# A residual kept centred beside its mean through layer 2's norms, and all query heads of layer 0 masked on VectorE

## The chip, the cores and the metric

One Trainium2 chip; the kernel runs on 8 of its cores, one batch element of 128 tokens by 128 features on each, with no traffic between cores. The metric is the device time in microseconds of the slowest core.

## The reference

Four transformer layers one after the other on x (8, 128, 128), all conditioned on a vector per batch element. Layers 0, 2 and 3 have an attention with 16 heads of 8 features and an MLP of 512; layer 1 is a linear attention. What matters for this change is the norms of layer 2 and the residual between them:

```
def _layernorm(x, w, b):
    mu = jnp.mean(x, axis=-1, keepdims=True)
    var = jnp.var(x, axis=-1, keepdims=True)
    return (x - mu) * jax.lax.rsqrt(var + EPS) * w + b      # EPS 1e-5
...
# end of layer 1
x = x + gate_msa * (silu(h) @ out_W + out_b)
# layer 2
xn = _modulate(_layernorm(x, ln1_w, ln1_b), shift_a, scale_a)
x = x + (attention(xn) @ wo + bo)
xn = _modulate(_layernorm(x, ln2_w, ln2_b), shift_f, scale_f)
x = x + (gelu(xn @ w1 + b1) @ w2 + b2)
```

Layer 3 has norms without a mean: x divided by its root mean square.

## The kernel before

All of a core's data fits one tile: tokens or features on the 128 partitions, 128 on the free axis. There are no loops over data; every engine has its program written out by hand, in order, and semaphores join them. The order on each engine is the order of the code, so an instruction that waits holds all behind it. All weights come in eleven loads (LOADS, in the order of use) that SyncE issues in the first 11 us.

The residual is summed in one bank of PSUM (STREAM): `add_x` multiplies x by the identity into it, a product with the bias follows, then the projection, whose end counts up sum_done. ScalarE copies the sum back to SBUF (`copy_x`, line 406) for the next sum. Eight norms are named by layer and place: 0a, 0m, 1a, 1s, 2a, 2m, 3a, 3m.

Norms 2a and 2m go like this. VectorE takes statistics of the sum (`statistics`, lines 483 and 486), and subtracts the mean (`centre`, line 501, for 2m from ScalarE's copy). ScalarE takes the root by a logarithm and an exponential (`root`, 413 and 415), under the table set natural_log_exp_and_others. TensorE turns the centred x (`centred_turn`, 698), and turns the root spread over the columns (`spread_root`, 704). VectorE scales the one (`modulate`, 512 or 514) and multiplies by the other into hT (524), from which the layer's products start. For 2m the scale is multiplied into the up-projection's weights by GpSimd (353).

Norms 3a and 3m need no mean: ScalarE squares the sum in PSUM and adds up the squares in one instruction (401, with a read of the accumulator), GpSimd raises them to the power -1/2 (`root`, 303), and x is turned uncentred.

In mlp(2) TensorE turns x and the root, then runs `add_x("down", 2)` (residual and bias) and a product for layer 3's values, and only then waits for hT and starts the up-projection.

In each attention K and Q are masked so that four heads at a time can be multiplied in one strip of 32 rows: K by VectorE (k_round, 547), Q by VectorE for heads 0 to 2 (q_heads, 553) and by ScalarE for head 3 (370). ScalarE also copies K (373), V (381) and in layer 0 a gate (383). TensorE multiplies first k_round by q_round into banks 0 to 3, from which VectorE takes maxima (556), then k_plain by q_heads into banks 4 to 7, to which it adds the negated maxima (`shift`, 16 products); in layer 0 the second set runs in the order of groups 0, 1, 3, 2, the last behind the gate copy. ScalarE then takes the exponentials (390), and sums and values follow.

At the end of layer 1, VectorE multiplies the weights o1 by the condition, which TensorE has spread over a bank (line 955, c_spread), into w_out1 (633).

Of the kernel before, what the change touches and what calls it, by code (L numbers as in the profile page):

```python
# [16 lines left out]
T, D = 128, 128  # L17
# [13 lines left out]
TINY = 1e-15  # L31

# [7 lines left out]
    (("cond1", 2 * D), ("q1", D), ("k1", D), ("v1", D), ("o1", D)),  # L40
# [15 lines left out]
ACT_HEADS = (3,)  # L56
DVE_HEADS = (0, 1, 2)
# [3 lines left out]
ACT_ROOTS = ("0m", "1a", "2a", "2m")  # L61
# [27 lines left out]
def build(nc, x_in, vec_in, mask_in, const_in, w_in, out):  # L89
    with ExitStack() as ctx:  # L90
# [20 lines left out]
        x = x_and_tiny[:, 0:D]  # L111
        x_biased = sb("x_biased", [T, D])
# [20 lines left out]
        w_out1 = sb("w_out1", [128, D])  # L133
# [59 lines left out]
        tiny_made = sem("tiny_made")  # L193
# [17 lines left out]
        diag_down0_ready, c_spread = sem("diag_down0_ready"), sem("c_spread")  # L211
# [53 lines left out]

        def vcol(name, i=0):
            at = VCOL[name].start + i
            return vec[:, at:at + 1]
# [22 lines left out]
        def _(pool):  # L291
# [3 lines left out]
            def root(which):  # L295

                if which[0] == "3":
                    pool.wait_ge(sum_sq_ready, ("3a", "3m").index(which) + 1)
# [14 lines left out]
            def modulation(which, scale, shift, g, b):  # L313
# [13 lines left out]
            nc.gpsimd.memset(x_and_tiny[:, D:], TINY).then_inc(tiny_made, 1)  # L327
            pool.wait_ge(vec_loaded, 16)
# [7 lines left out]
            nc.gpsimd.tensor_tensor(w_out0[:, :], wcol("o0"), gate_row[:, :], ALU.mult).then_inc(w_out0_ready, 1)  # L336
            pool.wait_ge(max_q_ready, 1)
# [15 lines left out]
            nc.gpsimd.tensor_scalar(w_up2[:, :, :].rearrange("p c d -> p (c d)"), w[:, WCOL["up2"]], mod_a[:, n:n + 1], None, ALU.mult)\  # L353
                .then_inc(w_up2_ready, 1)
            root("3a")
# [5 lines left out]
        def _(act):  # L361
            act.dma_start(vec[:, :], vec_in).then_inc(vec_loaded, 16)

            def attention(layer):
# [3 lines left out]
                for i in ACT_HEADS:  # L368
                    head = const[:, CCOL["of_head_scaled"].start + i:CCOL["of_head_scaled"].start + i + 1]
                    last = nc.scalar.activation(q_heads[:, i, :], bank(Q_BANK[layer]), ACT.Copy, scale=head)  # L370
                last.then_inc(q_heads_ready[1], 1)
# [25 lines left out]
            def copy_x(kind, layer, norm):  # L397

                if norm[0] == "3":
                    act.wait_ge(sum_done, sum_no(kind, layer))  # L400
                    nc.scalar.activation(square[:, :], bank(STREAM, D + 1), ACT.Square, accum_out=sum_sq[:, :]).then_inc(sum_sq_ready, 1)  # L401
                elif norm in ("1a", "2a"):
                    act.wait_ge(xhat_ready, norm_no(norm))
                else:
                    act.wait_ge(stats_read, norm_no(norm))
                nc.scalar.activation(x[:, :], bank(STREAM), ACT.Copy).then_inc(x_ready, 1)  # L406
# [50 lines left out]
            root("2m")  # L457
# [12 lines left out]
        def _(dve):  # L470
# [27 lines left out]
            def centre(which, src):  # L498

                dve.wait_ge(var_ready, norm_no(which))  # L500
                nc.vector.tensor_scalar(xhat[:, :], src, mv[:, 0:1], None, ALU.subtract).then_inc(xhat_ready, 1)  # L501

            def modulate(which):
                n = NORMS.index(which)
                if which in SPREAD:
# [5 lines left out]
                    if which == "2m":  # L511
                        nc.vector.tensor_copy(xa[:, :], tokens).then_inc(xa_ready, 1)
                    else:
                        nc.vector.tensor_scalar(xa[:, :], tokens, scale, None, ALU.mult).then_inc(xa_ready, 1)  # L514
                    if which in ("2a", "2m"):
                        dve.wait_ge(xa_ready, SPREAD.index(which) + 1)
                        dve.wait_ge(turned, norm_no(which))
                    else:
                        dve.wait_ge(turned, norm_no(which))
                        dve.wait_ge(xa_ready, SPREAD.index(which) + 1)  # L520
# [19 lines left out]
            def attention(layer):  # L540
# [8 lines left out]
                n = len(DVE_HEADS)  # L549
                q = bank(7).rearrange("p (o t) -> p o t", o=1).broadcast_to([D, n, T])  # L550
                at = CCOL["of_head_scaled"].start + DVE_HEADS[0]
                heads = const[:, at:at + n].rearrange("p (i o) -> p i o", o=1).broadcast_to([D, n, T])
                nc.vector.tensor_tensor(q_heads[:, DVE_HEADS[0]:DVE_HEADS[0] + n, :], q, heads, ALU.mult).then_inc(q_heads_ready[0], 1)
# [120 lines left out]
        def _(pe):  # L674
# [31 lines left out]
            def add_x(kind, layer):  # L706
                n = sum_no(kind, layer)
                if n > 1:
                    pe.wait_ge(x_ready, n - 1)
                if (kind, layer) in (("down", 2), ("out", 3)):  # L710
# [7 lines left out]
                elif (kind, layer) == ("out", 1):  # L718
                    pass
                elif n > 1:  # L720
# [6 lines left out]
            def attention(layer):  # L727
# [17 lines left out]
                elif layer == 2:  # L745
# [3 lines left out]
                    for c in range(FC):  # L749
                        if c == FC - 1:  # L750
                            pe.wait_ge(xhat_ready, norm_no("2a"))
                            centred_turn("2a", xhat[:, :])
# [41 lines left out]
                for g in range(NR):  # L794
                    if g == Q_BANK[layer]:
                        pe.wait_ge(q_heads_ready[1], a + 1)
# [4 lines left out]
                pe.wait_ge(q_heads_ready[1], a + 1)  # L801
# [41 lines left out]
                for g in range(NR):  # L843
                    shift(g)
# [15 lines left out]
                mm(bank(STREAM), att[:, :], w_out0[:, :] if layer == 0 else wcol(f"o{layer}"), start=False).then_inc(sum_done, 1)  # L860
# [10 lines left out]
            def mlp(layer):  # L871
# [12 lines left out]
                else:  # L884
                    for c in range(FC):
                        mm(bank(c), ident, up2_cols[:, c:c + 1].broadcast_to([128, T]), stop=False)
                    pe.wait_ge(xhat_ready, norm_no("2m"))
                    centred_turn("2m", xhat[:, :])
# [38 lines left out]
            centred_turn("1a", xhat[:, :])  # L927
# [27 lines left out]
            mm(bank(2), vcol("c").broadcast_to([128, T]), ident).then_inc(c_spread, 1)  # L955
# [4 lines left out]
            per_column(STREAM, bias_o1[:, :], start=False)  # L960
# [17 lines left out]
            mm(bank(STREAM), hs[:, :], w_out1[:, :], start=False).then_inc(sum_done, 1)  # L978
# [117 lines left out]
```

## Time and profile before

| | us |
|---|---|
| Median of 3 timed runs | 61.22 (61.02 to 61.38) |
| Profiled execution | 61.45 |
| its span, slowest core | 59.6 (the cores 58.7 to 59.6) |
| TensorE matmuls busy | 55.9 (94%) |
| TensorE weight loads busy | 46.0 (77%) |
| ScalarE busy | 31.6 (53%) |
| VectorE busy | 27.0 (45%) |
| GpSimd busy | 10.3 (17%) |

The span is from the first to the last instruction of a core in the profiled execution; 1.85 us lie outside it. A float32 product of 128 by 128 is two passes, each with a weight load (PEld) and a matmul (PE), at about 0.11 us a pass; the records of a pass are longer than that because passes overlap. In a timeline equal instructions are merged, and the time of a merged row runs from the first start to the last end.

### The profile page before, as it was taken

The page shows a single profiled execution, that of the slowest core. Times are in us where ns is not written, and L with a number is a line of the kernel's source. Part 1 is how long each engine was busy: PE and PEld are TensorE (multiplying, and loading weights), DVE is VectorE, ACT ScalarE, POOL GpSimd, SP SyncE. Part 2 cuts the span into 40 slices and gives each one's busy share as a digit, 9 for nine tenths or more (in the row PEclk, how much of TensorE's full clock was granted, in tenths as well). Part 3 has the DMA queues.
Part 4 walks back from the last instruction along what each step waited for, and adds up shares of the span by engine and source line. Part 5 has one row for each costly group of instructions (what it writes and reads, how often), then busy time and mean ns, then how long its engine had stood idle before and what let it go on. Part 6 is the DMA issues. An engine that isn't in the chain of part 4 may idle for free.

```text
span 59.6 us, 1405 instructions; the slowest of 8 cores (58.7 to 59.6 us)
## 1 busy us (share of the span) xinstructions
PE 55.9 (94%) x557; PEld 46.0 (77%) x557; DVE 27.0 (45%) x81; ACT 31.6 (53%) x76; POOL 10.3 (17%) x32
## 2 busy tenths in 40 slices
PE   4997999999999999999999999999999999999940
PEld 1325874998999999998885699979786499899930
DVE  0042579601682655660669930461048960112820
ACT  2684270763669904806905195198576097386400
POOL 3435003200000003757000730000210000050000
PEclk9999999999999999999999999999999999999999
DMA  0849298999999200000000000000000000000001
GB/s 0 107 93 262 50 203 134 246 276 315 284 342 348 94 10 0 0 11 5 0 0 5 0 0 11 0 0 0 0 0 0 0 0 11 0 0 0 0 0 44
DMA packets 2342, 4.25 MB, mean 71 GB/s; under 512 B 416, under 2 KB 1184, under 8 KB 2336
## 3 DMA queue, kind: packets, MB, share of 16 engines
q1 hardware_dynamic: 2160, 4.14, 26.1%
q8 instruction: 4, 0.07, 0.4%
q10 hardware_dynamic: 144, 0.03, 0.2%
q14 instruction: 2, 0.02, 0.1%
q0 software_dynamic: 32, 0.00, 0.0%
HBM read 4.10 MB, written 0.07 MB: 70 GB/s over the span
## 4 chain that ended last, share of the span: by engine, by line
PE 83%; DMA 6%; DVE 4%; issue 1%; SPq 1%; ACT 0%
PE psum L676 78%; DMA w<-weights 6%; PE psum L698 2%; PE psum L693 1%; DVE k_round L547 1%; DVE xhat L501 1%; DVE bn L483 1%; PE psum L704 1%; SPq L278 1%; DVE x_out L671 0%; ACT x_and_tiny L406 0%; DVE mv L486 0%
## 5 line engine op out<-in xcount | busy, mean ns | idle before, releaser
L676 PEld LDWEIGHTS psum<-ident_r,neg_max 128*128 128x128 f32 x48 | 5.8, 189 | 2.4 <-DVE neg_max L556 1.5
L556 DVE TENSOR_REDUCE neg_max<-psum 128x4 fp32r<-128x512 f32 x12 | 7.5, 685 | 0.5 <-PE psum L676 0.3
L676 PE MATMUL psum<-hT,w 128*128 128x128 f32 x46 | 6.8, 286 | 0.0
L676 PE MATMUL psum<-ident_r,neg_max 128*128 128x128 f32 x48 | 6.4, 281 | 0.0
L676 PEld LDWEIGHTS psum<-hT,w 128*128 128x128 f32 x46 | 5.7, 191 | 0.6 <-DVE hT L529 0.2
L390 ACT ACTIVATE probsT<-psum 128x512 f32<-128x512 f32 x8 | 4.2, 601 | 3.7 <-PE psum L676 3.7
L676 PE MATMUL psum<-const-bfloat16-1.0 128*128 128x512 bf16 x10 | 4.4, 601 | 0.8 <-PEq L1090 0.8
L564 DVE TENSOR_TENSOR att<-psum,inv_sums 128x128 f32<-128x128 f32 x3 | 0.9, 292 | 8.2 <-PE psum L676 5.4
L303 POOL TENSOR_TENSOR rstd<-sum_sq,minus_half 128x1 f32<-128x1 f32 x2 | 1.1, 560 | 17.5 <-ACT square L401 17.5
L676 PE MATMUL psum<-cnd,w 128*128 128x128 f32 x24 | 3.9, 274 | 0.0
L676 PE MATMUL psum<-probsT,const 128*32 128x128 f32 x96 | 3.8, 276 | 0.0
L676 PE MATMUL psum<-probsT,v_pad 128*32 128x128 f32 x96 | 3.7, 273 | 0.0
L676 PE MATMUL psum<-q_heads,k_plain 32*128 32x512 f32 x24 | 3.6, 637 | 0.0
L676 PEld LDWEIGHTS psum<-sil,w 128*128 128x128 f32 x16 | 2.6, 228 | 1.2 <-issue 1.2
L676 PEld LDWEIGHTS psum<-cnd,w 128*128 128x128 f32 x24 | 3.4, 193 | 0.1
L676 PE MATMUL psum<-vec,const 128*128 128x128 f32 x22 | 3.4, 274 | 0.0
L676 PE MATMUL psum<-sil,w 128*128 128x128 f32 (+1 forms) x16 | 3.1, 313 | 0.3 <-DMA w<-weights 0.3
L388 ACT ACTIVATE probsT<-psum,mask_bias 128x512 f32<-128x512 f32 x4 | 2.4, 689 | 1.8 <-PE psum L676 1.8
L676 PEld LDWEIGHTS psum<-const-bfloat16-1.0 128*128 128x128 bf16 x10 | 1.3, 134 | 2.7 <-issue 2.7
L514 DVE TENSOR_SCALAR xa<-psum,mod_a 128x128 f32<-128x128 f32 x3 | 1.1, 351 | 4.7 <-PE psum L698 4.7
L676 PE MATMUL psum<-const,vec 128*128 128x128 f32 x16 | 3.1, 287 | 0.0
L406 ACT ACTIVATE x_and_tiny<-psum 128x128 f32<-128x128 f32 x6 | 1.6, 268 | 2.6 <-DVE bn L483 2.6
(155 smaller groups left out, 116.7 us busy)
## 6 DMA issues: line engine op xcount, KB each, us to landing
w<-weights SPq DMA_DIRECT2D x3, 512.0 KB, 8.7
w<-weights SPq DMA_DIRECT2D x3, 256.0 KB, 5.2
w<-weights SPq DMA_DIRECT2D x2, 384.0 KB, 8.9
w<-weights SPq DMA_DIRECT2D x1, 320.0 KB, 4.8
w<-weights SPq DMA_DIRECT2D x1, 192.0 KB, 4.2
const<-constants SPq DMA_DIRECT2D x1, 136.0 KB, 2.6
w<-weights SPq DMA_DIRECT2D x1, 128.0 KB, 3.8
const<-constants SPq DMA_DIRECT2D x1, 68.0 KB, 3.7
```

The lines of the kernel that those rows point to most:

```text
L278: sp.dma_start(x[:, :], x_in).then_inc(x_loaded, 16)
L303: nc.gpsimd.tensor_tensor(rstd[:, :], of[:, :], minus_half[:, :], ALU.pow).then_inc(rstd_ready, 1)
L388: last = nc.scalar.activation(dst, bank(4 + g, BANK), ACT.Exp, bias=mask_bias[:, :])
L390: last = nc.scalar.activation(dst, bank(4 + g, BANK), ACT.Exp)
L406: nc.scalar.activation(x[:, :], bank(STREAM), ACT.Copy).then_inc(x_ready, 1)
L483: nc.vector.bn_stats(bn[:, :], src).then_inc(stats_read, 1)
L501: nc.vector.tensor_scalar(xhat[:, :], src, mv[:, 0:1], None, ALU.subtract).then_inc(xhat_ready, 1)
L514: nc.vector.tensor_scalar(xa[:, :], tokens, scale, None, ALU.mult).then_inc(xa_ready, 1)
L556: nc.vector.tensor_reduce(neg_max[:, g * NI:(g + 1) * NI], bank(g, BANK).rearrange("p (i k) -> p i k", i=NI), AX.X, ALU.max, negate=True). ...
L564: nc.vector.tensor_tensor(att[:, :], bank(1), inv_sums[:, :], ALU.mult).then_inc(att_ready, 1)
L676: return nc.tensor.matmul(out, lhsT, rhs, start=start, stop=stop)
L698: nc.tensor.transpose(bank(b, at=at), src, ident).then_inc(centred, 1)
```

## The change

x stays in SBUF as x_c, 130 columns wide: 128 centred, one with the constant sqrt(D EPS), one with the mean. It holds for the sums behind layer 1 and behind layer 2's attention. To keep the sum centred, everything that is added to it is multiplied by a centring matrix (identity minus 1/D, a column of zeros, a column of 1/D), loaded as one more item of load 5: the bias products take it as their right side, and the output weights of layers 1 and 2 are multiplied by it on TensorE (w_out1, w_out2) and copied by VectorE. The sum of squares of columns 0 to 128 is then D (var + EPS), so 2a and 2m are taken the way of 3a and 3m: Square on ScalarE, power on GpSimd, turn of x_c. VectorE's statistics and centring and ScalarE's logarithm and exponential for 2a and 2m fall away. The missing factor sqrt(D) is multiplied in with the scale of 2a and with the up-projection's weights of 2m.

The full residual is needed again by the sum behind layer 2's MLP: GpSimd adds the mean to the centred columns (x_full), and TensorE's `add_x("down", 2)` waits for it.

In layer 0 VectorE masks all four query heads and ScalarE none.

```diff
-ACT_HEADS = (3,)
-DVE_HEADS = (0, 1, 2)
+ACT_HEADS = {0: (), 2: (3,), 3: (3,)}
+DVE_HEADS = {0: 4, 2: 3, 3: 3}
-ACT_ROOTS = ("0m", "1a", "2a", "2m")
+ACT_ROOTS = ("0m", "1a")
+SQUARED = ("2a", "2m", "3a", "3m")
...
 # GpSimd
+            nc.gpsimd.memset(x_c[:, D:D + 1], EPS_ROW).then_inc(eps_col_made, 1)
...
             nc.gpsimd.tensor_tensor(w_out0[:, :], wcol("o0"), gate_row[:, :], ALU.mult).then_inc(w_out0_ready, 1)
+            wait_weights(pool, "centre")
+            nc.gpsimd.tensor_scalar(c_centre[:, :], centre_w, vcol("c"), None, ALU.mult).then_inc(c_centre_ready, 1)
...
+            root("2a")
             wait_weights(pool, "up2")
             pool.wait_ge(max_ready, NR * ATTENTIONS.index(2) + 1)
...
+            root("2m")
+            pool.wait_ge(x_ready, sum_no("out", 2))
+            nc.gpsimd.tensor_scalar(x[:, :], x_c[:, 0:D], x_c[:, D + 1:AUG], None, ALU.add).then_inc(x_full, 1)
             root("3a")
...
 # ScalarE, copy_x
+                if norm == "1a":
+                    nc.scalar.activation(x_c[:, D + 1:AUG], mv[:, 0:1], ACT.Copy).then_inc(x_ready, 1)
+                    return
+                if norm in SQUARED:
                     act.wait_ge(sum_done, sum_no(kind, layer))
                     nc.scalar.activation(square[:, :], bank(STREAM, D + 1), ACT.Square, accum_out=sum_sq[:, :]).then_inc(sum_sq_ready, 1)
...
+                if norm in ("2a", "2m"):
+                    nc.scalar.activation(x_c[:, :], bank(STREAM, AUG), ACT.Copy).then_inc(x_ready, 1)
...
 # ScalarE, end of layer 1
+            copy_x("out", 1, "2a")
             table("natural_log_exp_and_others")
-            root("2a")
-            copy_x("out", 1, "2a")
             attention(2)
             copy_x("out", 2, "2m")
-            root("2m")
...
 # VectorE
+                if layer == 2:
+                    dve.wait_ge(w_out2_done, 1)
+                    nc.vector.tensor_copy(w_out2[:, :], bank(0, AUG)).then_inc(w_out2_ready, 1)
...
-            dve.wait_ge(c_spread, 1)
-            wait_weights(dve, "o1")
-            nc.vector.tensor_tensor(w_out1[:, :], wcol("o1"), bank(2), ALU.mult).then_inc(w_out1_ready, 1)
+            dve.wait_ge(w_out1_done, 1)
+            nc.vector.tensor_copy(w_out1[:, :], bank(2, AUG)).then_inc(w_out1_ready, 1)
...
-            dve.wait_ge(sum_done, sum_no("out", 1))
-            statistics("2a", bank(STREAM))
-            centre("2a", bank(STREAM))
...
-            dve.wait_ge(sum_done, sum_no("out", 2))
-            statistics("2m", bank(STREAM))
-            dve.wait_ge(x_ready, sum_no("out", 2))
-            centre("2m", x[:, :])
...
 # TensorE, add_x
+                if (kind, layer) == ("down", 2):
+                    pe.wait_ge(x_full, 1)
...
+                    mm(bank(STREAM, AUG), ident, x_c[:, :], stop=False)
...
+                    mm(bank(STREAM, AUG), vcol("bo2").broadcast_to([128, T]), centre_w, start=False, stop=False)
...
 # TensorE, attention(2)
                 for g in range(NR):
+                    if (layer, g) == (2, NR - 1):
+                        mm(bank(0, AUG), wcol("o2"), centre_w).then_inc(w_out2_done, 1)
                     shift(g)
...
+                    pe.wait_ge(w_out2_ready, 1)
+                    mm(bank(STREAM, AUG), att[:, :], w_out2[:, :], start=False).then_inc(sum_done, 1)
...
 # TensorE, layer 1
-            mm(bank(2), vcol("c").broadcast_to([128, T]), ident).then_inc(c_spread, 1)
+            pe.wait_ge(c_centre_ready, 1)
+            mm(bank(2, AUG), wcol("o1"), c_centre[:, :]).then_inc(w_out1_done, 1)
...
-            per_column(STREAM, bias_o1[:, :], start=False)
+            mm(bank(STREAM, AUG), bias_o1[:, :].broadcast_to([128, T]), centre_w, start=False, stop=False)
```

## Rows read from the trace of the kernel before

**Rows 1.** The page: clock by slice, and the chain that ended last by engine.
```profile
PEclk9999999999999999999999999999999999999999
...
PE 83%; DMA 6%; DVE 4%; issue 1%; SPq 1%; ACT 0%
```

**Rows 2.** The chain in order of time: start us, us, what.
```profile
28.41 0.31 DVE bn L483
...
38.36 0.31 DVE bn L483
```

**Rows 3.** Timeline, layer 0: start us, us, engine line op names shapes, [idle before <-releaser].
```profile
7.62 0.69 DVE L547 TENSOR_TENSOR k_round<-psum,const 128x512 fp32r<-128x512 f32 x1 [0.58 <-PE psum L676]
...
8.23 0.55 DVE L553 TENSOR_TENSOR q_heads<-psum,const 128x384 f32<-128x384 f32 x1
...
8.69 0.28 ACT L383 ACTIVATE gate_a<-psum 128x128 f32<-128x128 f32 x1
...
10.13 1.87 PEld L676 LDWEIGHTS psum<-ident_r,neg_max 128*128 128x128 f32 x16 [0.76 <-issue]
```

**Rows 4.** Timeline, end of layer 1 and norm 2a.
```profile
27.85 1.28 ACT L451 ACT_TABLE_LOAD   x1
...
28.15 0.29 POOL L349 TENSOR_SCALAR mod_a<-cnd,vec 128x1 f32<-128x1 f32 x1
...
29.76 0.29 PE L704 MATMUL psum<-const,rstd 128*128 128x128 f32 x1
...
30.16 0.29 DVE L524 TENSOR_TENSOR hT<-psum,xa 128x128 f32<-128x128 f32 x1
...
31.25 0.28 ACT L367 ACTIVATE q_round<-psum 128x128 fp32r<-128x128 f32 x1 [1.41 <-PE psum L676]
```

**Rows 5.** Timeline, layer 2's attention, the last two from narrow windows.
```profile
32.29 1.14 PE L676 MATMUL psum<-q_heads,k_plain 32*128 32x512 f32 x8
...
33.36 2.02 PEld L676 LDWEIGHTS psum<-ident_r,neg_max 128*128 128x128 f32 x16 [0.76 <-DVE neg_max L556]
...
34.36 0.41 PEld L676 LDWEIGHTS psum<-ident_r,neg_max 128*128 128x128 f32 x3
...
34.85 0.18 PEld L676 LDWEIGHTS psum<-ident_r,neg_max 128*128 128x128 f32 x1
```

**Rows 6.** Timeline, norm 2m.
```profile
39.56 0.30 PEld L676 LDWEIGHTS psum<-x_and_tiny,const 128*128 128x128 f32 x2
...
40.38 0.97 PEld L676 LDWEIGHTS psum<-hT,w_up 128*128 128x128 f32 x8
```

**Rows 7.** Timeline, norms 3a (42.49 on) and 3m (52.84 on).
```profile
42.49 0.28 ACT L401 ACTIVATE square<-psum 128x129 f32<-128x129 f32 x1 [0.64 <-PE psum L676]
...
42.76 0.27 ACT L406 ACTIVATE x_and_tiny<-psum 128x128 f32<-128x128 f32 x1
42.94 0.57 POOL L303 TENSOR_TENSOR rstd<-sum_sq,minus_half 128x1 f32<-128x1 f32 x1 [8.17 <-ACT square L401]
...
43.56 0.13 PEld L704 LDWEIGHTS psum<-const,rstd 128*128 128x128 f32 x1
...
52.84 0.55 POOL L303 TENSOR_TENSOR rstd<-sum_sq,minus_half 128x1 f32<-128x1 f32 x1 [9.34 <-ACT square L401]
...
53.37 0.45 POOL L358 TENSOR_TENSOR x_biased<-x_and_tiny,rows 128x128 f32<-128x128 f32 x1
...
53.96 0.29 DVE L522 SCALAR_TENSOR_TENSOR hT<-psum,xa 128x128 f32<-128x128 f32 x1 [0.20 <-PE psum L704]
```

**Rows 8.** Groups by line on GpSimd: names shapes xcount | busy us, mean ns | idle.
```profile
L353 POOL TENSOR_SCALAR w_up<-w,mod_a 128x512 f32<-128x512 f32 x1 | 1.6, 1584 | 4.7 <-DVE neg_max L556 4.7
...
L316 POOL TENSOR_SCALAR mod_a<-cnd,vec 128x1 f32<-128x1 f32 x3 | 0.8, 265 | 0.6 <-DVE cnd L538 0.6
...
L325 POOL MEMSET v_pad<- 128x512 f32 x1 | 0.5, 524 | 0.4 <-DVE xhat L496 0.4
...
L358 POOL TENSOR_TENSOR x_biased<-x_and_tiny,rows 128x128 f32<-128x128 f32 x1 | 0.5, 453 | 0.0
```

More of the change, by code:

```diff
@@ L31 @@
 TINY = 1e-15
+EPS_ROW = (D * EPS) ** 0.5
+AUG = D + 2
 LOADS = [
@@ L192, in build @@
         half_made, ones_made, ident_r_made = sem("half_made"), sem("ones_made"), sem("ident_r_made")
-        tiny_made = sem("tiny_made")
+        tiny_made, eps_col_made, x_full = sem("tiny_made"), sem("eps_col_made"), sem("x_full")
+        c_centre_ready = sem("c_centre_ready")
+        w_out2_done, w_out2_ready = sem("w_out2_done"), sem("w_out2_ready")
         v_zeroed, eps_made = sem("v_zeroed"), sem("eps_made")
@@ L295, in root @@
             def root(which):
-                if which[0] == "3":
-                    pool.wait_ge(sum_sq_ready, ("3a", "3m").index(which) + 1)
+                if which in SQUARED:
+                    pool.wait_ge(sum_sq_ready, SQUARED.index(which) + 1)
                     of = sum_sq
@@ L367, in attention @@
                 nc.scalar.activation(q_round[:, :], bank(Q_BANK[layer]), ACT.Copy, scale=SCALE).then_inc(q_round_ready, 1)
-                for i in ACT_HEADS:
+                for i in ACT_HEADS[layer]:
                     head = const[:, CCOL["of_head_scaled"].start + i:CCOL["of_head_scaled"].start + i + 1]
-                    last = nc.scalar.activation(q_heads[:, i, :], bank(Q_BANK[layer]), ACT.Copy, scale=head)
-                last.then_inc(q_heads_ready[1], 1)
+                    nc.scalar.activation(q_heads[:, i, :], bank(Q_BANK[layer]), ACT.Copy, scale=head).then_inc(q_heads_ready[1], 1)
                 act.wait_ge(k_round_ready, a + 1)
@@ L500, in centre @@
                 dve.wait_ge(var_ready, norm_no(which))
[L501 removed]
+                nc.vector.tensor_scalar(x_c[:, 0:D], src, mv[:, 0:1], None, ALU.subtract).then_inc(xhat_ready, 1)
             def modulate(which):
@@ L512, in modulate @@
                         nc.vector.tensor_copy(xa[:, :], tokens).then_inc(xa_ready, 1)
+                    elif which == "2a":
+                        nc.vector.tensor_scalar(xa[:, :], tokens, scale, float(D) ** 0.5, ALU.mult, ALU.mult).then_inc(xa_ready, 1)
                     else:
                         nc.vector.tensor_scalar(xa[:, :], tokens, scale, None, ALU.mult).then_inc(xa_ready, 1)
[L515 to L520, printed above, removed]
+                    dve.wait_ge(turned, norm_no(which))
+                    dve.wait_ge(xa_ready, SPREAD.index(which) + 1)
                     if which[0] == "3":
@@ L548, in attention @@
                 dve.wait_ge(q_again, a + 1)
-                n = len(DVE_HEADS)
+                n = DVE_HEADS[layer]
                 q = bank(7).rearrange("p (o t) -> p o t", o=1).broadcast_to([D, n, T])
-                at = CCOL["of_head_scaled"].start + DVE_HEADS[0]
+                at = CCOL["of_head_scaled"].start
                 heads = const[:, at:at + n].rearrange("p (i o) -> p i o", o=1).broadcast_to([D, n, T])
-                nc.vector.tensor_tensor(q_heads[:, DVE_HEADS[0]:DVE_HEADS[0] + n, :], q, heads, ALU.mult).then_inc(q_heads_ready[0], 1)
+                nc.vector.tensor_tensor(q_heads[:, 0:n, :], q, heads, ALU.mult).then_inc(q_heads_ready[0], 1)
                 for g in range(NR):
@@ L707, in add_x @@
                 n = sum_no(kind, layer)
-                if n > 1:
+                if (kind, layer) == ("down", 2):
+                    pe.wait_ge(x_full, 1)
+                elif n > 1:
                     pe.wait_ge(x_ready, n - 1)
-                if (kind, layer) in (("down", 2), ("out", 3)):
+                if layer in (1, 2) and kind == "out":
+                    pe.wait_ge(eps_col_made, 1)
+                    mm(bank(STREAM, AUG), ident, x_c[:, :], stop=False)
+                elif (kind, layer) in (("down", 2), ("out", 3)):
                     pe.wait_ge(tiny_made, 1)
@@ L719, in add_x @@
                     pass
+                elif (kind, layer) == ("out", 2):
+                    mm(bank(STREAM, AUG), vcol("bo2").broadcast_to([128, T]), centre_w, start=False, stop=False)
                 elif n > 1:
@@ L750, in attention @@
                         if c == FC - 1:
-                            pe.wait_ge(xhat_ready, norm_no("2a"))
-                            centred_turn("2a", xhat[:, :])
+                            pe.wait_ge(x_ready, sum_no("out", 1))
+                            centred_turn("2a", x_c[:, 0:D])
                         m = NORMS.index("2m")
@@ L800, in attention @@
                 pe.wait_ge(q_heads_ready[0], a + 1)
-                pe.wait_ge(q_heads_ready[1], a + 1)
+                if ACT_HEADS[layer]:
+                    pe.wait_ge(q_heads_ready[1], a)
                 pe.wait_ge(k_ready, a + 1)
@@ L859, in attention @@
                     pe.wait_ge(w_out0_ready, 1)
-                mm(bank(STREAM), att[:, :], w_out0[:, :] if layer == 0 else wcol(f"o{layer}"), start=False).then_inc(sum_done, 1)
+                if layer == 2:
+                    pe.wait_ge(w_out2_ready, 1)
+                    mm(bank(STREAM, AUG), att[:, :], w_out2[:, :], start=False).then_inc(sum_done, 1)
+                else:
+                    mm(bank(STREAM), att[:, :], w_out0[:, :] if layer == 0 else wcol("o3"), start=False).then_inc(sum_done, 1)
             def condition(b, at, name, halves=(0, 1), last=False):
@@ L886, in mlp @@
                         mm(bank(c), ident, up2_cols[:, c:c + 1].broadcast_to([128, T]), stop=False)
-                    pe.wait_ge(xhat_ready, norm_no("2m"))
-                    centred_turn("2m", xhat[:, :])
+                    pe.wait_ge(x_ready, sum_no("out", 2))
+                    centred_turn("2m", x_c[:, 0:D])
                     spread_root("2m")
@@ L977, in _ @@
             pe.wait_ge(w_out1_ready, 1)
-            mm(bank(STREAM), hs[:, :], w_out1[:, :], start=False).then_inc(sum_done, 1)
+            mm(bank(STREAM, AUG), hs[:, :], w_out1[:, :], start=False).then_inc(sum_done, 1)
             attention(2)
```

27 lines of the change are left out of this document (15 added, 12 removed).

## The prediction

> **What bounds the kernel now.** I read the chain of waits first: 83% of the span is TensorE, the rest short visits to other engines, and the granted clock is full in every slice [rows 1]. So a change counts only where TensorE stands still for another engine, or where it gets more passes. The chain in order of time shows two such stops that this change is about, the norms of layer 2 (2a and 2m); each begins with VectorE's statistics as soon as the sum is there, at 28.41 and 38.36 [rows 2]. Then I read the timelines of four places: the four-head mask of layer 0, norm 2a, the shifts of layer 2's attention, norm 2m, and beside them norms 3a and 3m, which already work with one sum of squares and so price the new form.
>
> **Part 1: layer 0's head mask.** ScalarE loses its one head. Nothing behind it moves up: its k copy waits for VectorE's k_round, which ends at 8.31 (7.62 + 0.69), and the v copy and the gate copy (8.69 to 8.97) follow [rows 3]. VectorE's mask grows from 384 to 512 columns. k_round has that size and takes 0.69 against 0.55, so the mask ends at 8.92 instead of 8.78, and three of TensorE's four groups start 0.14 later, at 8.98. The fourth waits for the gate copy, which did not move; it is the last of its block, and the first shift comes behind it at 10.13. In layer 2, where all four groups start together at 32.29, the first shift comes 1.07 later, at 33.36 [rows 3, 5]; 8.98 + 1.07 = 10.05 is still before 10.13. The cost has the ends -0.08 (the three groups were the limit in part) and +0.14 (they push the fourth in full); I take 0, since by both bounds the first shift can stay at 10.13.
>
> **Part 2: norm 2a, out of layer 1.** Now it takes 1.75 from the statistics (28.41) to the product hT (30.16) [rows 2, 4]. After the change ScalarE squares at 28.41 and copies x 0.27 later, GpSimd's power starts 0.45 after the square and takes 0.57, and the load of its transpose comes 0.05 behind it, 1.07 after the square (3a: 42.49, 42.76, 42.94, 43.56) [rows 7]. On 2a's clock the copy ends at 28.95 and x is turned from 29.0 on and scaled by 29.8; the power runs from 28.86 to 29.42, the load comes at 29.48, the transpose takes its 0.29 (29.76 now) [rows 4] and ends by 29.80, and hT starts at about 29.84. Saved: 0.32. GpSimd is free from 28.44 (28.15 + 0.29). The table load that stood at 27.85 moves behind the copy, 28.98 to 30.26, and its next user, q_round, comes at 31.25 - 0.32 = 30.93: hidden, by 0.67 [rows 4]. The low end is from 3m, where hT starts 1.12 after the power (52.84 to 53.96) [rows 7] and not 0.98 as in my sum, because TensorE is busy with gate shifts ahead of the root's transpose: 0.18 saved. 2a has only one short product there; I take 0.31, range 0.18 to 0.33.
>
> **Part 3: the products with 130 columns.** Forming o1 times the centred condition takes the place of one two-pass product and one VectorE multiply by others as long. GpSimd's 130-column product for it sits in its long idle stretch before layer 1's query maximum. The projection of o2 is new: two passes, 0.22, ahead of the last group of shifts in layer 2. TensorE waits there for the last max: of the loads from 34.36 on, three stand at a pitch of 0.11, so the slot behind them is 34.70, and the next load comes at 34.85 [rows 5]. 0.15 of the 0.22 is covered and 0.07 stays; the exponentials and sums behind follow at once, so it reaches the end. If the cover were gone it would be 0.22. VectorE copies the result while it waits for the attention's values. Columns 129 and 130 of a pass of 0.11 are under 2 ns; for a dozen passes 0.01 to 0.02. Part 3: +0.08. The load with the centring matrix grows by 65 KB, so the loads behind it land a little later; TensorE waits for none of them now, so I put it at 0.
>
> **Part 4: norm 2m, and the wait that the change adds.** Now the up-projection starts at 40.38, 2.02 after the statistics; TensorE fills the time with the residual, bias and v3 products, six loads from 39.56 on, which at 0.11 each end at 40.22, and then waits for hT [rows 6]. With the sum of squares the steps of part 2 give: copy done 38.90, root's load 39.43, hT from 39.79 to 40.08 (0.29 as at 30.16), up-projection at 40.13: 0.25 saved.
> But the residual that those products read is no longer what ScalarE copied. GpSimd must add the mean back (x_full), after its power for this norm, and TensorE waits for it in order: behind that wait stand the residual passes, the bias, v3, and then all of the up-projection. The power starts at 38.36 + 0.45 = 38.81; GpSimd's next instruction starts 0.52 after it (52.84 to 53.37) [rows 7], so x_full starts at 39.33. No row shows its length. GpSimd's tensor_scalar takes 0.265 with one column and 1.584 with 512 [rows 8], 2.58 ns per column, which makes 0.265 + 127 x 2.58 ns = 0.59 for 128. A two-input operation of this very size takes 0.453. Half of the 512-column row is 0.79, and its quarter 0.40. I take 0.59, as the operation and its pointer operand are the same. Then x_full ends at 39.92, the first residual load is at 39.97, and six loads later (0.66) the up-projection starts at 40.63 against 40.38: the gain of 0.25 has become a loss of 0.25. By 0.40 it is 40.44 (+0.06), by the two-input row 40.49 (+0.11), by 0.79 it is 40.83 (+0.45).
> The GPSIMD Engine Reference of the Trainium skill, section Engine selection, says that one-input operations run at roughly line rate there. The row of 1.584 for 512 columns speaks against it; what such a rate would give is rival 1.
> The gelus and everything after them follow the up-projection as before, their table load being done by 40.3.
>
> **The sum.** 0 - 0.31 + 0.08 + 0.25 = +0.02 us. On the profiled execution (span 59.6, time 61.45, so 1.85 outside the span) that is 61.47; the three timed runs have a median of 61.22, 0.23 below that execution, so I forecast 61.24. What a measurement can tell from no change is about 0.5%, 0.3 us.
>
> **Rival 1: a short x_full.** If GpSimd's tensor_scalar ran at the rate of its memset (0.524 for 512 columns, 1.02 ns each at most) [rows 8], x_full would take 0.265 + 0.13 = 0.39, the up-projection would start at 40.43, part 4 would cost 0.05 instead of 0.25, and the total would be -0.18: 61.0. For it: the memset row. Against it: the only wide tensor_scalar. Chance 0.20, most of it still within 0.5%.
>
> **Rival 2: x_full decides for the worse.** TensorE stands in order behind it, so each 0.1 us of x_full is 0.1 us of the kernel. From 0.88 us (0.59 + 0.29) on, the kernel is measurably slower; at 0.95, six tenths of the 512-column row, it is 61.6. For it: that row as the nearest of the kind, and that VectorE scales and multiplies at the same time. Against: the 0.453 of a two-input operation. Chance 0.12.
>
> **Rival 3: the norms give what they save.** If the residual products do not hold the up-projection, the total is -0.31 + 0.08 - 0.25 = -0.48: 60.7. Against it: even with 0.40 for x_full TensorE is the last to arrive. Chance 0.05.
>
> **Rival 4: the squaring needs another function table.** In 3a and 3m it runs under the gelu and the exponential tables; in 2a it would run under silu's. A load of 1.28 [rows 4] ahead of it would give 61.24 + 1.28 = 62.5. The code writes its table loads out and has none there. Chance 0.03.
>
> **How the numbers follow.** The forecast case has 0.60. Faster by over 0.5%: rival 3 with 0.05, a third of rival 1 with 0.07, and 0.04 from the low ends of part 1 and of part 4's bounds together. That is 0.16. Slower: rivals 2 and 4 with 0.15, and 0.03 from parts 1 and 2 at their high ends (+0.14, +0.13) together: 0.18. The rest, 0.66, is no change. The range takes in rival 1 whole with 0.1 below it for part 1, and above the forecast the high ends of parts 1 and 2: 60.9 to 61.55.
>
> **What would show it.** Right: VectorE has no statistics at 28.4 and 38.4; hT of 2a starts 1.4 to 1.5 after its square; GpSimd shows x_full for 0.5 to 0.65 right behind the power, and TensorE's residual load names it as releaser, after 0.4 to 0.5 of idle time behind the root's transpose; the up-projection starts 2.2 to 2.3 after the sum. Layer 0's first shift stays at 10.1. It is wrong if x_full differs much from 0.59, if 2a's root comes later after its square than 3a's did, or if layer 0's first shift moves past 10.2.

## The result and the profile after

| | before | after |
|---|---|---|
| Timed runs, median | 61.22 us (61.02 to 61.38) | 61.74 us (61.72 to 61.91) |
| Profiled execution | 61.45 us | 61.74 us |
| From layer 0's k_round to the start of x_out, median of eight cores | 49.73 us | 50.30 us |

The change costs 0.9%: ratio 1.0094, 95% interval 1.0072 to 1.0117. Some executions of these kernels come out some per cent longer whatever the edit; ratios and intervals here and below leave them out, medians and ranges in microseconds include them. The third row leaves out the start, where the landing of the first loads scatters by some tenths of a microsecond between cores. It grows by 0.56 us, close to the 0.52 between the medians, and it can be cut at instructions that both kernels have. Medians over the eight cores, in us:

| stretch | before | after | differs by | forecast |
|---|---|---|---|---|
| k_round to layer 0's first shift | 2.503 | 2.504 | 0 | 0 (part 1) |
| then to layer 1's silu (hs) | 17.25 | 17.26 | +0.02 | +0.01 to 0.02 (part 3) |
| hs to hT of 2a | 2.784 | 2.921 | **+0.14** | **-0.31** (part 2) |
| first to last exponential of layer 2 | 1.492 | 1.564 | +0.07 | +0.07 (part 3) |
| layer 2's att to hT of 2m | 2.549 | 2.292 | -0.26 | -0.25 (part 4) |
| hT of 2m to the first gelu | 0.870 | 1.459 | +0.59 | +0.50 (part 4) |

The rest is equal to 0.01. First layer 0 in the timeline of after, slowest core, to be set beside [rows 3] (columns here and below: start, time, engine, line, operation, tiles, idle time before and what ended it):

```profile
7.36 0.69 DVE L563 TENSOR_TENSOR k_round<-psum,const 128x512 fp32r<-128x512 f32 x1 [0.58 <-PE psum L687]
7.97 0.68 DVE L569 TENSOR_TENSOR q_heads<-psum,const 128x512 f32<-128x512 f32 x1
8.42 0.27 ACT L399 ACTIVATE gate_a<-psum 128x128 f32<-128x128 f32 x1
...
9.86 0.52 PEld L687 LDWEIGHTS psum<-ident_r,neg_max 128*128 128x128 f32 x4 [0.76 <-issue]
```

k_round starts 0.26 earlier than in [rows 3], and the first shift 0.27 earlier (9.86 against 10.13): VectorE's longer mask pushes nothing. Norm 2a, beside [rows 4] and with the steps of 3a in [rows 7]:

```profile
28.18 0.28 ACT L420 ACTIVATE square<-psum 128x129 f32<-128x129 f32 x1 [0.58 <-PE psum L687]
28.44 0.27 ACT L424 ACTIVATE x_c<-psum 128x130 f32<-128x130 f32 x1
28.63 0.57 POOL L313 TENSOR_TENSOR rstd<-sum_sq,minus_half 128x1 f32<-128x1 f32 x1 [0.42 <-ACT square L420]
28.73 1.28 ACT L472 ACT_TABLE_LOAD   x1
...
29.18 0.35 DVE L532 TENSOR_SCALAR xa<-psum,mod_a 128x128 f32<-128x128 f32 x1 [0.62 <-PE psum L709]
29.25 0.13 PEld L715 LDWEIGHTS psum<-const,rstd 128*128 128x128 f32 x1
...
30.07 0.29 DVE L540 TENSOR_TENSOR hT<-psum,xa 128x128 f32<-128x128 f32 x1 [0.54 <-PE psum L715]
```

Every step up to the root's load keeps its place: 0.26, 0.45 and 1.07 after the square, as forecast. Then hT, due 1.43 after the square, starts at 1.89. The chain of waits of the same stretch (start, time, what) shows the hole:

```profile
29.18 0.36 DVE xa L532
29.54 0.03 issue
29.57 0.02 DVEq L536
29.59 0.47 issue
30.07 0.30 DVE hT L540
```

L536 is VectorE's wait for the turned root. It passes at 29.59, the other operand has been ready since 29.54, and hT starts 0.47 later. "issue" is time in which the engine waited for nothing that the profile shows. The same hole is there on every core, and no other instruction of VectorE, ScalarE or GpSimd in either trace has one of its size, apart from GpSimd's DMA issue in the start of both kernels (at 1.2 us, 0.59 behind what released it). Norm 2m, beside [rows 6]:

```profile
38.34 0.28 ACT L420 ACTIVATE square<-psum 128x129 f32<-128x129 f32 x1 [0.98 <-PE psum L687]
...
38.78 0.55 POOL L313 TENSOR_TENSOR rstd<-sum_sq,minus_half 128x1 f32<-128x1 f32 x1 [5.00 <-ACT square L420]
...
39.33 0.64 POOL L371 TENSOR_SCALAR x_and_tiny<-x_c 128x128 f32<-128x128 f32 x1
...
39.39 0.13 PEld L715 LDWEIGHTS psum<-const,rstd 128*128 128x128 f32 x1 [0.33 <-POOL rstd L313]
...
39.75 0.29 DVE L540 TENSOR_TENSOR hT<-psum,xa 128x128 f32<-128x128 f32 x1
40.02 0.30 PEld L687 LDWEIGHTS psum<-x_and_tiny,const 128*128 128x128 f32 x2 [0.49 <-POOL x_and_tiny L371]
...
40.68 0.64 PEld L687 LDWEIGHTS psum<-hT,w_up 128*128 128x128 f32 x5
```

hT is there at 40.04, but TensorE stands behind GpSimd's x_full (the row of 0.64) until 40.02, and the up-projection starts at 40.68, 2.35 after the square. It was 2.02 after the sum [rows 6].

### The profile page after: what moved, and what is told of

Same layout as the page of the kernel before. It is cut to its first block, busy times and chain, and to the rows that moved or that the text cites. A ratio compares the mean times of both kernels' runs of the same rounds, so it can differ in the third digit from the quotient of the medians.

```text
span 60.0 us, 1409 instructions; the slowest of 8 cores (59.1 to 60.0 us)
## 1 busy us (share of the span) xinstructions
PE 55.8 (93%) x559; PEld 45.9 (77%) x559; DVE 25.9 (43%) x76; ACT 31.1 (52%) x75; POOL 11.9 (20%) x37
## 4 chain that ended last, share of the span: by engine, by line
PE 86%; DVE 5%; POOL 2%; issue 2%; ACT 1%; DVEq 0%
PE psum L687 83%; DVE k_round L563 2%; PE psum L709 1%; PE psum L704 1%; POOL x_and_tiny L371 1%; DVE q_heads L569 1%; POOL rstd L313 1%; ACT square L420 1%; DVE xa L532 1%; PE psum L715 1%; DVE hT L540 1%; DVE x_out L682 0%; DVEq L536 0%
## 5 line engine op out<-in xcount | busy, mean ns | idle before, releaser
L313 POOL TENSOR_TENSOR rstd<-sum_sq,minus_half 128x1 f32<-128x1 f32 x4 | 2.2, 559 | 18.1 <-ACT square L420 18.1
L687 PEld LDWEIGHTS psum<-vec,const 128*128 128x128 f32 x22 | 3.0, 194 | 0.0
L687 PEld LDWEIGHTS psum<-probsT,v_pad 128*32 128x32 f32 x96 | 2.7, 110 | 0.0
L420 ACT ACTIVATE square<-psum 128x129 f32<-128x129 f32 x4 | 1.1, 279 | 3.1 <-PE psum L687 3.1
```

Source lines behind the costliest of these rows:

```text
L687: return nc.tensor.matmul(out, lhsT, rhs, start=start, stop=stop)
```

## The experiments

Theory A for the hole in 2a: VectorE's instruction stream (the sequence of its instructions as they are fetched and issued) has a break at a fixed place, counted in instructions, where the next one comes late, and hT has come to stand right behind it. Theory B: it belongs to the scaling with two operands or to the order of hT's waits. A third, theory C, was that VectorE reads the root's bank while TensorE writes others. The edit `pad` puts k one-column memsets on VectorE in layer 0, where it waits for the attention's values; all other instructions keep their order and only shift by k places.

```diff
+                if layer == 0:
+                    for i in range(k):
+                        nc.vector.memset(pad[:, i:i + 1], 0.0)
                 if layer == 3:
                     dve.wait_ge(inv_ready, a + 1)
```

**After with four and with eight memsets.**

> The changed kernel with four one-column memsets on VectorE in layer 0's attention, where it waits for the values. What is to be told apart is the 0.47 us between the last release of hT in norm 2a (29.59 on core 4) and its start (30.07). Theory A: VectorE's instruction stream pauses for about 0.47 us at one place of the program, counted in its own instructions; with four more ahead of it the place moves four instructions earlier, into the idle time ahead of late_cols, and costs nothing there. Then hT of 2a starts about 1.45 after its square instead of 1.89, and the time falls by 0.43, to about 61.3. Theory B (the scaling with two operands, or the order of its waits, holds hT up): no change, 61.7. Theory C (reading the root's bank while TensorE writes others): no change, 61.7.

> As the run before with eight memsets. Theory A: the pause moves eight instructions earlier than in the changed kernel, into the statistics of norm 1s (the addition of epsilon behind the aggregation), where the root on GpSimd waits for it; hT of 2a starts early again, but hs of layer 1 comes 0.3 to 0.45 later, and the total lies within 0.15 of the changed kernel, 61.6 to 61.75. Theories B and C: no change anywhere, 61.7.

Measured: 61.37 us with four (ratio to before 1.0016, 1.0000 to 1.0031) and 61.41 with eight (1.0016, 0.9994 to 1.0038). Adding instructions has made the kernel faster, by 0.37 and 0.33 us between the medians, and in the ratio to before from 1.0094 to 1.0016. The timeline of after with four memsets, on core 4:

```profile
27.89 0.28 ACT L421 ACTIVATE square<-psum 128x129 f32<-128x129 f32 x1 [0.58 <-PE psum L691]
...
28.89 0.35 DVE L533 TENSOR_SCALAR xa<-psum,mod_a 128x128 f32<-128x128 f32 x1 [0.62 <-PE psum L713]
28.96 0.13 PEld L719 LDWEIGHTS psum<-const,rstd 128*128 128x128 f32 x1
...
29.35 0.29 DVE L541 TENSOR_TENSOR hT<-psum,xa 128x128 f32<-128x128 f32 x1
```

hT starts 1.46 after the square, and the root's load still stands at 1.07. The stretch from hs to hT of 2a is 2.495 in both, 0.43 below after and 0.29 below before. The first half of theory A holds; theories B and C had forecast no change. With eight memsets I had expected a new hole further back, and there was none.

**After with the scale and the waits of 2a as before.** The scale takes one operand; the factor sqrt(D) of 2a is left out.

```diff
-nc.vector.tensor_scalar(xa[:, :], tokens, scale, float(D) ** 0.5, ALU.mult, ALU.mult).then_inc(xa_ready, 1)
+nc.vector.tensor_scalar(xa[:, :], tokens, scale, None, ALU.mult).then_inc(xa_ready, 1)
-                    dve.wait_ge(turned, norm_no(which))
                     dve.wait_ge(xa_ready, SPREAD.index(which) + 1)
+                    dve.wait_ge(turned, norm_no(which))
```

> The changed kernel with the scaling of 2a by one operand, as before the change (the factor sqrt(D) of the first norm is left out, so its numbers are smaller), and hT's two waits in the order of before. Theory B: hT of 2a starts about 1.45 after its square and the time falls to about 61.3. Theories A and C: hT stays at 1.89 and the time at 61.7.

Measured: 61.77 us, ratio 1.0076 (1.0061 to 1.0091). The hole is where it was, on core 4:

```profile
27.66 0.28 ACT L420 ACTIVATE square<-psum 128x129 f32<-128x129 f32 x1 [0.58 <-PE psum L689]
...
29.58 0.29 DVE L542 TENSOR_TENSOR hT<-psum,xa 128x128 f32<-128x128 f32 x1 [0.57 <-PE psum L717]
```

1.92 after the square. Theory B falls. The other order of the waits makes things slightly worse (hs to hT of 2a 2.968 instead of 2.921, and att to hT of 2m 2.362 instead of 2.292), and it shows one thing more: the wait that stands alone ahead of hT is now the one for xa, passed at 29.12 on this core, and hT starts 0.46 behind that. The hole follows the separate wait, whichever semaphore it is for.

**Before with four memsets.**

> The kernel before with the same four memsets. Theory A: before the change the pause stood where VectorE waits for GpSimd's root of 1s and cost nothing; four more instructions move it ahead of that, into the statistics of 1s, and hs and all behind it come 0.2 to 0.45 later: 61.4 to 61.65. Theories B and C, and the memsets being free where they stand: no change, 61.2.

Measured: 61.19 us, ratio 0.9994 (0.9976 to 1.0012), no stretch changed. I had expected 61.4 to 61.65. With the run of eight this was the second miss of theory A as it stood, and both were of one kind: it said that the break costs time wherever an engine waits for what stands behind it, and it does not.

The trace has two further things. It has a record of its own for each wait that stands alone (where an instruction waits for more than one semaphore, only the last wait is part of it); counted below are all of VectorE's records, these waits included.
**After with one memset.**

> The kernel after with one memset of one column on VectorE in layer 0's attention, where four stood in the first run of this kind. Theory A, made exact from the instruction fetches of the four runs before: VectorE's instruction stream has a break ahead of the 60th instruction of its records (in the kernel after, ahead of hT of norm 2a, right behind a stand-alone wait). The fetching of instructions runs ahead of the execution until it meets a stand-alone wait; at the break it stops for 0.47 us. That costs time only where the break stands closely behind a stand-alone wait that is released last. With one memset the break stands ahead of that wait instead of behind it, so the stop passes while VectorE waits: hT of 2a starts 1.44 to 1.50 us after the square, 61.3 us, and the 8 KB instruction fetch that came 0.66 after hT's start comes about 1.6 us earlier, 1.15 us behind the release of the stand-alone wait at line 528. Rival C, that the memsets act by their time or number: one has a quarter of the effect of four, hT 1.8 after the square, 61.65 us.

VectorE's rows in the timeline of this kernel on core 4:

```profile
27.97 0.16 DVE L663 TENSOR_TENSOR late_cols<-psum,vec 128x2 f32<-128x2 f32 x1 [1.68 <-PE psum L691]
28.75 0.35 DVE L533 TENSOR_SCALAR xa<-psum,mod_a 128x128 f32<-128x128 f32 x1 [0.62 <-PE psum L713]
29.21 0.29 DVE L541 TENSOR_TENSOR hT<-psum,xa 128x128 f32<-128x128 f32 x1
```

hT starts 0.46 after xa (0.89 in after), and hs to hT takes 2.494: one memset does all that four do. The hole is no matter of how much is added, only of which instruction follows the wait. The fetch now comes 8.6 us behind hT of 1a. Here is what moved through the DMA engines in 40 slices of 0.1 us, from 28 us on in after and from 27 us on in this kernel, both on core 4:

```profile
GB/s 0 0 0 0 0 0 0 0 0 0 0 0 0 0 0 0 0 0 0 0 0 0 0 0 0 0 0 82 0 0 0 0 0 0 0 0 0 0 0 0
```

```profile
GB/s 0 0 0 0 0 0 0 0 0 0 0 0 0 0 0 0 0 0 0 0 0 82 0 0 0 0 0 0 0 0 0 0 0 0 0 0 0 0 0 0
```

The fetch is at 30.7 in after, 1.1 behind the release of the wait at L536 (29.59), and at 29.1 here, 1.1 behind the stand-alone wait that follows late_cols (27.97 + 0.02). The times, 61.59 to 63.06 us (ratio 1.0044, 0.9989 to 1.0099), are too wide to judge by; here and in the three runs that follow it is the trace that is read.

**After with four memsets right behind hT of 2a.**

> The kernel after with four memsets of one column on VectorE directly behind hT of norm 2a instead of in layer 0. Theory A: what stands behind the break cannot move it: hT of 2a starts 1.89 us after the square as in the kernel after, 61.75 us (up to 61.85 if the memsets delay anything behind). Rival C, that any four more instructions help, or that the length of the whole stream decides: 61.3 us.

Measured: 61.93 us, ratio 1.0084 (1.0044 to 1.0124). The hole stays, on core 4:

```profile
28.02 0.28 ACT L421 ACTIVATE square<-psum 128x129 f32<-128x129 f32 x1 [0.58 <-PE psum L690]
...
29.89 0.29 DVE L541 TENSOR_TENSOR hT<-psum,xa 128x128 f32<-128x128 f32 x1 [0.52 <-PE psum L718]
```

1.87 after the square. What stands behind the break does not count, nor does the number of instructions in all.

**After, and before, with fourteen memsets.** This puts the break right behind another stand-alone wait, the one for k_inv in layer 1.

> The kernel after with fourteen memsets of one column in layer 0's attention. Theory A: the break now stands ahead of layer 1's context product, closely behind a stand-alone wait of VectorE for its own k_inv. That wait ends 0.19 us before the product starts today, so the stop of 0.47 leaves the product about 0.28 to 0.30 us late; hT of 2a comes 1.44 to 1.50 after its square; all in all 61.6 us (61.35 of the first run with four memsets, and 0.25 to 0.3 more). Rival C, that enough memsets simply remove the stop: context at its old distance from hT of 1a (2.75 us), 61.35 us. If the fourteen memsets themselves delay layer 0's attention, the stretch from its first gelu back shows it.

> The kernel before with the same fourteen memsets. Theory A: the break exists in the kernel before as well and is hidden there; fourteen memsets put it ahead of the context product, which starts 3.03 to 3.06 us after hT of 1a instead of 2.75: 61.5 us, slower than before by 0.25 to 0.3 though nothing of the change is in it. Rival C or any theory by which the stop belongs to the change: 61.2 us, context at 2.75.

VectorE on core 3, first the kernel before as it was, then before with fourteen memsets, then after with fourteen:

```profile
20.66 0.29 DVE L524 TENSOR_TENSOR hT<-psum,xa 128x128 f32<-128x128 f32 x1
...
23.41 0.35 DVE L624 SCALAR_TENSOR_TENSOR context<-psum,k_inv,const 128x128 f32<-128x128 f32 x1 [0.23 <-PE psum L676]
```

```profile
21.12 0.29 DVE L525 TENSOR_TENSOR hT<-psum,xa 128x128 f32<-128x128 f32 x1
...
24.16 0.35 DVE L628 SCALAR_TENSOR_TENSOR context<-psum,k_inv,const 128x128 f32<-128x128 f32 x1 [0.52 <-PE psum L680]
```

```profile
21.26 0.29 DVE L541 TENSOR_TENSOR hT<-psum,xa 128x128 f32<-128x128 f32 x1
...
24.30 0.35 DVE L647 SCALAR_TENSOR_TENSOR context<-psum,k_inv,const 128x128 f32<-128x128 f32 x1 [0.52 <-PE psum L691]
```

From hT of 1a to the context product: 2.75, 3.04 and 3.04 us. The 0.29 appears in both kernels at the instruction and of the size that theory A named, and it stays to the end: the stretch from k_round to x_out is 50.03 in before with fourteen (49.73 without) and 50.17 in after with fourteen (49.87 with one, 49.86 with four). The time of after with fourteen is 62.09 us, ratio 1.0096 (1.0036 to 1.0157). The times of before with fourteen (61.67 to 63.44 us) give no usable ratio, but all eight cores of its profile show the 0.29. So the break belongs to neither kernel's arithmetic: before has it too, and had it hidden.

**Without x_full.** Base is after with four memsets. GpSimd's addition of the mean is dropped; TensorE adds the centred columns, and the mean as a broadcast column.

```diff
-            pool.wait_ge(x_ready, sum_no("out", 2))
-            nc.gpsimd.tensor_scalar(x[:, :], x_c[:, 0:D], x_c[:, D + 1:AUG], None, ALU.add).then_inc(x_full, 1)
...
                     centred_turn("2m", x_c[:, 0:D])
+                    mm(bank(STREAM, D + 1), ident, x_c[:, 0:D + 1], stop=False)
                     spread_root("2m")
-                    add_x("down", 2)
+                    mm(bank(STREAM), ident, x_c[:, D + 1:AUG].broadcast_to([T, D]), start=False, stop=False)
+                    per_column(STREAM, vcol("bdown2"), start=False)
```

> The first run's kernel (after with four memsets) without GpSimd's x_full: TensorE adds the centred columns (two passes) between the turn of x and the root's product, and the mean as one broadcast column by the identity (two passes) behind it; then bias, v3 and the up-projection as before. If the wait for x_full is what part 4 lost: the residual needs only ScalarE's copy, the root's load stays at 1.07 after the square, six loads behind it end at 1.75 to 1.85, hT starts at 1.43, and the up-projection starts 1.80 to 1.90 after the square instead of 2.35 (2.02 after the sum in the kernel before): 0.45 to 0.5 less than the first run, 60.9 us, ratio to before 0.994. Rival: the residual passes push the root's product by 0.1 to 0.2 and hT with it, so that the up-projection comes at 2.0: 61.0 to 61.1 us. Rival: something else than x_full paces the up-projection (weights of GpSimd, the table load that ends 1.9 after the square, the first gelu): 61.2 to 61.3 us.

Measured: 60.74 us against 61.27 for before on the same chip, ratio 0.9913 (0.9883 to 0.9943), **0.9% faster than before, and so faster than both kernels**. The timeline, on core 4:

```profile
37.60 0.28 ACT L419 ACTIVATE square<-psum 128x129 f32<-128x129 f32 x1 [0.97 <-PE psum L689]
...
38.29 0.30 PEld L689 LDWEIGHTS psum<-x_c,const 128*128 128x128 f32 x2
...
38.66 0.13 PEld L717 LDWEIGHTS psum<-const,rstd 128*128 128x128 f32 x1
38.66 0.32 PE L717 MATMUL psum<-const,rstd 128*128 128x128 f32 x1
38.66 0.35 PEld L689 LDWEIGHTS psum<-x_c,const 128*128 128x128 f32 x2
...
39.02 0.29 DVE L539 TENSOR_TENSOR hT<-psum,xa 128x128 f32<-128x128 f32 x1
...
39.38 0.97 PEld L689 LDWEIGHTS psum<-hT,w_up 128*128 128x128 f32 x8
```

Two passes more on TensorE, and the up-projection starts 1.78 after the square instead of 2.35. The centred residual fills the gap ahead of the root, whose load keeps its 1.06. k_round to x_out takes 49.29, 0.57 less than with x_full and 0.44 less than before. This shows that the loss of part 4 was the wait for x_full: the up-projection starts 0.36 behind the start of hT now, where it was 0.93 with x_full and 0.34 in before (medians of the cores).

**And the o2 product one group earlier.**

```diff
-                    if (layer, g) == (2, NR - 1):
+                    if (layer, g) == (2, NR - 2):
```

> The run before it, with the product of o2 and the centring matrix (two passes, 0.22) moved from ahead of the last group of shifts in layer 2 to ahead of the third. By part 3's reasoning the 0.07 that the product sticks out then falls on group 2, and the gap ahead of group 3, 0.15, takes it up: the stretch from the first to the last exponential of layer 2 goes from 1.56 back to 1.49 us, 60.8 us, ratio to before 0.993. Rival: ScalarE's exponentials pace these groups, so that 0.07 at the third is still there at the end: 1.56 and 60.9 us.

Measured: 60.82 us, ratio 0.9925 (0.9900 to 0.9951), no better. The first to the last exponential takes 1.61 instead of 1.56, and from there to att 1.886 instead of 1.933; the two add up to 3.496 both times, and 3.424 in before. The 0.07 is paid at both places. TensorE's weight loads on core 4 say why, first with the product ahead of the last group, then one group earlier:

```profile
32.53 1.41 PEld L689 LDWEIGHTS psum<-ident_r,neg_max 128*128 128x128 f32 x12 [0.76 <-DVE neg_max L571]
33.87 0.30 PEld L689 LDWEIGHTS psum<-w 128*128 128x128 f32 x2
34.09 0.53 PEld L689 LDWEIGHTS psum<-ident_r,neg_max 128*128 128x128 f32 x4
```

```profile
32.50 0.97 PEld L689 LDWEIGHTS psum<-ident_r,neg_max 128*128 128x128 f32 x8 [0.76 <-DVE neg_max L571]
33.39 0.30 PEld L689 LDWEIGHTS psum<-w 128*128 128x128 f32 x2
33.61 0.97 PEld L689 LDWEIGHTS psum<-ident_r,neg_max 128*128 128x128 f32 x8
```

Both times TensorE runs through without a stop, and the last group's first load comes 1.558 behind the first shift load (1.491 in before, where TensorE waits there; medians of the cores). The product had used up the one gap already where it stood: 0.22 less a gap of 0.15 leaves 0.07, from either place. The rival, ScalarE's exponentials, is not needed for it.

**Part 1 undone**, on after with four memsets.

```diff
-ACT_HEADS = {0: (), 2: (3,), 3: (3,)}
-DVE_HEADS = {0: 4, 2: 3, 3: 3}
+ACT_HEADS = {0: (3,), 2: (3,), 3: (3,)}
+DVE_HEADS = {0: 3, 2: 3, 3: 3}
```

> The first run's kernel (after with four memsets) with part 1 undone: ScalarE masks head 3 of layer 0 again and VectorE 384 columns. If part 1 is worth nothing, as forecast: the first shift load stays 3.50 us after the first hT and the time is the first run's, 61.35 us. If VectorE's longer mask had pushed it: 0.08 to 0.14 faster. If ScalarE's free slot had been a gain: up to 0.08 slower.

Measured: 61.38 us, ratio 1.0017 (0.9993 to 1.0041), against 61.37 and 1.0016 with the part in. The stretch to the first shift is 2.506 against 2.504. So part 1 is worth nothing in sum; whether it has a cost and a gain that cancel is not told apart.

## Why the prediction was wrong

It said 61.24 us with a range to 61.55, and 61.74 came.

**Part 1** (0): right, to 0.001 us in the stretch, and by the run that undoes it.

**Part 2** (-0.31): this is the step that failed. "hT starts at about 29.84", 1.43 after the square, was a sum of the steps of 3a, and all of them were right up to the root's transpose. hT then came 1.89 after the square. The step from the end of the root's transpose to hT was put at 0.04 (29.80 to 29.84), and it took 0.50 (29.57 to 30.07). The sum priced the norm by what its instructions wait for; the price of VectorE reaching its next instruction is in no such row as long as it is hidden. Taking out the statistics and the centring of 2a (three records) and the wait for o1's weights in layer 1 (one) moved hT from the 64th record of VectorE's stream to the 60th. With the break moved by one place, part 2 is -0.29, 0.02 from the forecast. The break turned it into +0.14. Of the rivals none had this; the slow side of the range, made of the high ends of parts 1 and 2, was 0.19 too short.

**Part 3** (+0.08): 0.07 at the last shifts and 0.02 in the products of 130 columns, 0.09 in all. The 0.07 came from a gap read off [rows 5], and the last group's load, 0.067 later, bears it out; the later thought that the product could be hidden one group earlier did not hold, since the gap is there only once.

**Part 4** (+0.25): the mechanism was right, the size short by 0.08: the gain of 0.25 was 0.26, the loss behind x_full 0.59 instead of 0.50. x_full took 0.64 and not 0.59, and it started 0.55 after the power started instead of 0.52; the up-projection came 2.35 after the sum, where 2.2 to 2.3 was named. The interpolation between 1 and 512 columns is low by 8% at 128. The Trainium skill's GPSIMD Engine Reference, section Engine selection, has one-input operations at roughly line rate; the 0.64 us for 128 columns speaks against it here, as the 1.58 for 512 did, and rival 1, which asked for 0.39, falls.

**The sum** by the stretches is 0 + 0.14 + 0.09 + 0.33 = +0.56, against +0.56 from k_round to x_out and +0.52 between the medians. The two errors, 0.45 in part 2 and 0.08 in part 4, had the same sign. With the break hidden, after stands 0.13 above before in that stretch, where the forecast had 0.02, and its 61.37 us lie in the range.

## What to carry to other kernels

When "issue" appears in the chain ahead of a VectorE instruction whose inputs are all released, add one harmless instruction far ahead of it, where the engine is idle: if the hole goes, it was the stream and not the data. Here one, four and eight memsets cost nothing, but fourteen put the break where it cost 0.29 us, so look at the timeline again. A comparison of two versions whose instruction counts differ can carry a difference of 0.3 to 0.4 us (0.29 and 0.43 here) that has nothing to do with either, so compare stretch by stretch before judging an edit by the total. And ask of each transfer of work to GpSimd who stands in order behind it: here two more passes on TensorE, which the profile of before shows as 94% busy, gave back 0.57 us, since they filled a stop.

## What the runs showed of the hardware

The Trainium skill has such blocks, in Advanced Engine Details and Errata, section ISA Cache: two lines of 16 KB each per engine, 128 KB in all on TensorE. The size of the fetches on this queue is 8 KB here, so for VectorE that figure isn't seen; 16 KB fetches occur on another instruction queue, four per execution.
- The fetching runs ahead of the execution by about 0.03 us per instruction up to the next stand-alone wait (0.13 to 0.14 us for four places). This is an estimate worked out from the fetches of after and before with memsets, and with it the places and sizes of the last four such runs were told beforehand.
- GpSimd's addition of a column to 128x128 took 0.64 us, against 0.45 for a two-input operation of the same size and 1.58 for the multiplication of 128x512 [rows 8].
